# Batch 2's attention turned by VectorE and placed by DMA instead of transposed by TensorE

## What was changed

Batch 2's attention goes the way of batch 3's: VectorE turns it, 16 DMAs on the SyncE queue place it in a new tile `steps`, and `mix(2, l)` reads it there; the rows of q are written in the permuted order for it too, and the host lays out batch 2's x columns to match. TensorE's transposes of batch 2 and ScalarE's four copies of them go. Batch 2's energies move behind `mix(0, 1)`, its exponentials and normalising ahead of batch 1's copies, and banks, waits and the order on the queue follow. GpSimd rounds thirds 11 and 14 too, and the rounding of several thirds on VectorE is moved later. The FFN's halves `f_hi`, `f_lo`, `last_hi`, `last_lo` lie in `steps`.

```diff
-        last_attn = ctxT[:, LT:2 * LT, :]
+
+        steps = sb("steps", [P, NT * H], F32)
+        attn_at = [attn, attn, steps[:].rearrange("p (n h) -> p n h", n=NT), ctxT[:, LT:2 * LT, :]]
         hT = sb("hT", [P, 2, KT * L], F32)
         halves = [hT[:, i, :].bitcast(F16).rearrange("p (m k l) -> p m k l", m=2, k=KT) for i in range(2)]
         hT_hi, hT_lo = [[h[:, m, :, :] for h in halves] for m in range(2)]
-        turned_attn = hT[:, 0, :].rearrange("p (j t c) -> p j t c", t=LT, c=32)
-        last_attnT = hT[:, 1, :].rearrange("p (i k n) -> p i k n", i=4, k=NT)
+        attn_blocks = hT[:, 0, :].rearrange("p (j t c) -> p j t c", t=LT, c=32)
+
+        placed = [steps[:].rearrange("p (i k n) -> p i k n", i=4, k=NT),
+                  hT[:, 1, :].rearrange("p (i k n) -> p i k n", i=4, k=NT)]
...
-        t_bank = [e_bank, e_bank, [bank[6], bank[7], bank[2], bank[6]]]
-
-        mix_bank = [[bank[2], bank[3], bank[2], bank[3]]] * 2 + [[bank[7], bank[3], bank[2], bank[6]]] * 2
+        t_bank = [e_bank, [bank[6], bank[7], bank[2], bank[6]]]
+
+        mix_bank = [[bank[i] for i in order] for order in ([2, 3, 2, 3], [3, 2, 3, 2], [6, 7, 3, 2], [6, 7, 3, 2])]
...
-            def place_attn(half):
-
-                sp.wait_ge(attn_turned, NT)
+            def place_attn(b, half):
+
+                sp.wait_ge(attn_turned, (b - 1) * NT)
                 for i in range(2 * half, 2 * half + 2):
                     for g in range(4):
-                        sp.dma_start(last_attnT[32 * g:32 * (g + 1), i, :, :].rearrange("p k n -> p (k n)"),
-                                     turned_attn[32 * i:32 * (i + 1), 4 * g:4 * (g + 1), :, :].rearrange("p k t c -> p (k t c)")
-                                     ).then_inc(last_landed, 16)
+                        sp.dma_start(placed[b - 2][32 * g:32 * (g + 1), i, :, :].rearrange("p k n -> p (k n)"),
+                                     attn_blocks[32 * i:32 * (i + 1), 4 * g:4 * (g + 1), :, :].rearrange("p k t c -> p (k t c)")
+                                     ).then_inc(attn_landed[b - 2], 16)
...
             load_weights(7)
+            place_attn(2, 0)
+            place_attn(2, 1)
             load_xT(2)
             load_column(2)
             load_weights(8)
             load_x(3)
-            load_column(3)
             sp.dma_start(down_s[:], down_scale.rearrange("(a h) -> a h", a=1).broadcast_to([P, H])
                          ).then_inc(down_s_landed, 16)
+            load_column(3)
             load_weights(9)
             load_column(4)
+            load_column(5)
+            place_attn(3, 0)
+            load_xT(3)
+            place_attn(3, 1)
             load_weights(10)
             load_weights(11)
-            load_column(5)
-            place_attn(0)
-            load_xT(3)
-            place_attn(1)
-            load_weights(12)
             place_rows(0)
-            for t in range(13, 3 * NJ):
+            for t in range(12, 3 * NJ):
                 load_weights(t)
...
             ln_factors(0, 0)
-            round_weights(2)
+            add_magic(2)
+            subtract_magic(2)
             ln_factors(1, 0)
-            round_weights(5)
+            add_magic(5)
             ln_factors(0, 1)
             ln_factors(2, 0)
-            round_weights(8)
+            subtract_magic(5)
+            ln_factors(3, 0)
+            add_magic(8)
             pool.wait_ge(bound_done, 2)
             nc.gpsimd.tensor_tensor(bound_inv[:], bound[:], minus_half[:, 0:2], ALU.pow).then_inc(bound_done, 1)
+            subtract_magic(8)
+            add_magic(11)
+            subtract_magic(11)
             ln_factors(1, 1)
+            add_magic(14)
+            subtract_magic(14)
...
-            def turn_attn():
+            def turn_attn(b):
+                if b == NB - 1:
+
+                    dve.wait_ge(attn_landed[0], 16 * 16)
                 for n in range(NT):
-                    dve.wait_ge(attn_done, (NB - 1) * NT + n + 1)
-                    nc.vector.transpose(turned_attn[:, :, n, :], last_attn[:, n, :].rearrange("p (j c) -> p j c", c=32)
+                    dve.wait_ge(attn_done, b * NT + n + 1)
+                    nc.vector.transpose(attn_blocks[:, :, n, :], attn_at[b][:, n, :].rearrange("p (j c) -> p j c", c=32)
                                         ).then_inc(attn_turned, 1)
...
             invert_sum(1, 2)
             invert_sum(1, 3)
             subtract_magic(1)
+            x1_rows(0, 1)
+            for n in range(NT):
+                energy_max(2, n)
+                if n >= 2:
+                    invert_sum(2, n - 2)
+            invert_sum(2, 2)
+            x_parts(1)
+            invert_sum(2, 3)
+            x1_rows(0, 2)
+            x_statistics(1)
+            turn_attn(2)
             magic_numbers(4)
-            x1_rows(0, 1)
-            x_parts(1)
-            x_statistics(1)
-            x1_rows(0, 2)
-
             x1_rows(0, 3)
             magic_numbers(5)
             round_weights(3)
             x1_rows(1, 0)
-            for n in range(NT):
-                energy_max(2, n)
             magic_numbers(6)
             for l in range(3):
                 h_parts(0, l)
-            for n in range(NT):
-                invert_sum(2, n)
-            round_weights(4)
-            magic_numbers(7)
             x1_rows(1, 1)
             last = NB - 1
             for n in range(NT):
@@ -618,34 +633,35 @@
             for n in range(NT):
                 invert_sum(last, n)
             x1_rows(1, 2)
-            turn_attn()
+            turn_attn(last)
             x1_rows(1, 3)
-            round_weights(6)
+            round_weights(4)
             x_parts(2)
             x_statistics(2)
-            magic_numbers(8)
+            magic_numbers(7)
             x1_rows(2, 0)
             turn_rows(0)
+            add_magic(6)
             x1_rows(2, 1)
             x_parts(last)
             x_statistics(last)
+            subtract_magic(6)
             x1_rows(2, 2)
-            round_weights(7)
+            magic_numbers(8)
             x1_rows(2, 3)
             bound_products()
+            round_weights(7)
+            x1_rows(last, 0)
             magic_numbers(9)
-            x1_rows(last, 0)
-            scale_products()
-            add_magic(9)
-            magic_numbers(10)
             for k in range(KT):
                 copy_hT_lo(0, k)
+            scale_products()
+            magic_numbers(10)
             x1_rows(last, 1)
             x1_rows(last, 2)
             dve.wait_ge(down_s_landed, 16)
             nc.vector.tensor_scalar_mul(down_s[:], down_s[:], -0.5 / W_SHIFT).then_inc(down_s_done, 1)
             x1_rows(last, 3)
-            subtract_magic(9)
             magic_numbers(11)
...
             for n in range(NT):
                 exponentials(1, n)
+            copy_qk(2, 1)
             shift_weights(3)
             for n in range(NT):
                 normalise(1, n)
-            copy_qk(2, 1)
+
+            for n in range(NT):
+                exponentials(2, n)
+            for n in range(NT):
+                normalise(2, n)
             square_column(0)
-            square_column(1)
-
+            shift_weights(4)
             for k in range(NT):
                 copy_attnT(1, k)
-            shift_weights(4)
             shift_weights(5)
-            square_column(2)
-            for n in range(NT):
-                exponentials(2, n)
+            square_column(1)
             copy_qk(3, 0)
             copy_qk(3, 1)
-            for n in range(NT):
-                normalise(2, n)
+            square_column(2)
             shift_weights(6)
             square_column(3)
@@ -877,17 +888,15 @@
                 exponentials(3, n)
             for n in range(NT):
                 normalise(3, n)
-            for k in range(NT):
-                copy_attnT(2, k)
             for l in range(LT):
                 layernorm(0, l)
+            square_column(4)
             shift_weights(7)
-            square_column(4)
+            square_column(5)
             shift_weights(8)
-            square_column(5)
-            shift_weights(9)
             for k in range(KT):
                 copy_hT_hi(0, k)
+            shift_weights(9)
             shift_weights(10)
             scale_down(0)
...
             def energies(b):
                 pe.wait_ge(qk_done, b * 2 + 2)
                 for n in range(NT):
-                    if b == NB - 1:
+                    if b == 1:
+
+                        pe.wait_ge(attnT_done, n + 1)
+                    elif b:
                         pe.wait_ge(exp_done, (b - 1) * NT + (n + 1))
-                    elif b:
-
-                        pe.wait_ge(attnT_done, (b - 1) * NT + (n + 1))
                     mm(e_bank[n][:], qT[:, b % 2, n * P:(n + 1) * P], kT[:, b % 2, :], start=True, stop=True
                        ).then_inc(energy_filled, 1)
@@ -981,13 +988,13 @@
                 if b == 0:
```

(159 more changed lines are left out.)

## The computation

```python
def attn(xn, ctx, Wq, bq, Wk, bk):
    q = einsum("bnc,dc->bnd", ctx, Wq) + bq          # d = 128
    k = einsum("bnc,dc->bnd", ctx, Wk) + bk
    a = softmax(einsum("bnd,bmd->bnm", q, k), -1)
    return einsum("bln,bmn->blm", xn, a)             # needs a transposed
x = x + attn(layernorm(x), ctx, Wq, bq, Wk, bk)
h = layernorm(x)
# gate_w, up_w: 512x1536, down_w: 1536x512, rounded to float8_e4m3 and back
g = silu((h @ fp8(gate_w)) * gate_scale) * ((h @ fp8(up_w)) * up_scale)
x = x + (g @ fp8(down_w)) * down_scale
```

## Where the time went without the edit

| what | value |
| --- | --- |
| median of 3 runs | 347.96 us |
| the profiled execution: time, span | 347.56 us, 345.8 us |
| busy: TensorE (PE), VectorE (DVE), ScalarE (ACT), GpSimd (POOL) | 340.4, 218.6, 176.3, 131.6 us |
| granted TensorE clock, mean | 1.0 |
| PE busy of 4.90 to 92.90 us (the attention) | 88.0 us of 88.0 |
| DVE busy of 30.90 to 63.60 us, of 63.60 to 92.90 us | 27.96 of 32.70, 27.43 of 29.30 us |
| DVE busy of 92.90 to 150.00 us (FFN of batch 0) | 46.61 of 57.10 us |
| moved by DMA in the slice of 43.2 to 51.9 us | 387 GB/s |
| size of a load of a column, of xT, of x for a batch | 1024 KB each |
| chain that ended last | PE 96%, DVE 2%, DMA 1% |

### Its profile

How to read it: one execution, slowest core, us unless ns; L and a number is a source line. 1 busy time by engine, 2 the same in 40 slices (tenths; PEclk the granted TensorE clock), 3 DMA queues, 4 the chain that set the end, 5 groups by cost and what they waited for, 6 DMA issues and landing times.

```text
span 345.8 us, 4297 instructions
## 1 busy us (share of the span) xinstructions
PE 340.4 (98%) x1409; PEld 157.5 (46%) x1409; DVE 218.6 (63%) x346; ACT 176.3 (51%) x266; POOL 131.6 (38%) x94
## 2 busy tenths in 40 slices
PE   8999999999999999999999999999999999999995
PEld 5454544544444444444444444444444444444442
DVE  0699888989978888856556527654653553243246
ACT  2578769760765664634377363555823323422230
POOL 1066624075000100016069725714993029980001
PEclk9999999999999999999999999999999999999999
DMA  7999799385332002200000220000013002420003
GB/s 237 425 416 413 301 387 367 116 238 140 122 113 70 0 2 65 57 0 0 0 0 1 62 61 3 0 0 0 0 45 77 0 2 90 183 91 0 2 0 121
DMA packets 12493, 36.35 MB, mean 105 GB/s; under 512 B 2368, under 2 KB 2624, under 8 KB 10688
## 3 DMA queue, kind: packets, MB, share of 16 engines
q1 hardware_dynamic: 12192, 35.80, 29.3%
q10 hardware_dynamic: 288, 0.39, 0.3%
HBM read 26.75 MB, written 4.19 MB: 90 GB/s over the span
## 4 chain that ended last, share of the span: by engine, by line
PE 96%; DVE 2%; DMA 1%; issue 0%; DVEq 0%
PE bank L1065 24%; PE bank L1064 24%; PE bank L1013 16%; PE bank L1074 11%; PE bank L1073 11%; PE bank L964 4%; PE bank L977 4%; PE bank L992 2%; DMA ctxT<-in_ctx_cols 1%; DVE attnT L745 1%; DVE attnT L740 1%; PE bank L1056 0%; DVEq L739 0%
## 5 line engine op out<-in xcount | busy, mean ns | idle before, releaser
L657 DVE SCALAR_TENSOR_TENSOR attn<-bank,scales,attn 128x512 f32<-128x512 f32 x48 | 36.0, 749 | 73.9 <-PE bank L1065 71.3
L1064 PE MATMUL bank<-hT,gate_q 128*128 128x512 f16 x192 | 72.8, 379 | 0.0
L1065 PE MATMUL bank<-hT,gate_q 128*128 128x512 f16 x192 | 72.8, 379 | 0.0
L1064 PE MATMUL bank<-hT,up_q 128*128 128x512 f16 x192 | 72.8, 379 | 0.0
L1065 PE MATMUL bank<-hT,up_q 128*128 128x512 f16 x192 | 72.8, 379 | 0.0
L903 ACT ACTIVATE f_hi<-attn 128x512 f16<-128x512 f32 x46 | 29.0, 630 | 82.1 <-DVE attn L657 82.1
L1073 PE MATMUL bank<-down_q,f_hi 128*128 (+1 forms) x184 | 69.7, 379 | 0.0
L1074 PE MATMUL bank<-down_q,f_lo 128*128 (+1 forms) x184 | 69.7, 379 | 0.0
L662 DVE TENSOR_TENSOR f_lo<-attn,f_hi 128x512 f16<-128x512 f32 x46 | 44.2, 961 | 29.9 <-ACT f_hi L903 29.9
L900 ACT ACTIVATE attn<-bank,scales 128x512 f32<-128x512 f32 x48 | 32.7, 681 | 42.4 <-PE bank L1065 42.3
L343 POOL TENSOR_TENSOR magic<-magic,raw 128x1024 f32<-128x1024 f32 x18 | 44.5, 2474 | 15.0 <-ACT raw L768 13.4
(11 more groups left out here) (94 smaller groups left out, 403.8 us busy)
## 6 DMA issues: line engine op xcount, KB each, us to landing
raw<-in_w_all SPq DMA_DIRECT2D x18, 512.0 KB, 6.8
column<-in_w_cols SPq DMA_DIRECT2D x6, 1024.0 KB, 10.9
x_all<-in_x_rows SPq DMA_DIRECT2D x4, 1024.0 KB, 12.2
xT<-in_x_cols SPq DMA_DIRECT2D x4, 1024.0 KB, 8.5
ctxT<-ctxT SPq DMA_DIRECT2D x64, 64.0 KB, 2.0
out_x<-x_all SPq DMA_DIRECT2D x12, 256.0 KB, 2.0
ctxT<-in_ctx_cols SPq DMA_DIRECT2D x7, 256.0 KB, 6.7
hT<-hT SPq DMA_DIRECT2D x16, 64.0 KB, 3.1
```

The lines of the kernel that those rows point to most:

```text
L657: nc.vector.scalar_tensor_tensor(fused[:, q, :], gu_bank[q][1][:], col(scales, j * 2 + (IT + q)), silu[:, q, :], ALU.mult, ALU.mult).then_ ...
L1064: mm(dst[:], lhsT, hT_hi[b % 2][:, k, :], start=(k == 0), stop=False)
L1065: t = mm(dst[:], lhsT, hT_lo[b % 2][:, k, :], start=False, stop=(k == KT - 1))
```

## Timing with the edit

Slower: a run takes 6.0% more time than it did.

The changed kernel takes 368.12 us (median of 6 runs, 367.51 to 370.51) against 347.85 us (347.13 to 348.62) before: a ratio of 1.0597, 95% interval 1.0564 to 1.063, or 20.3 us more. The profiled execution has a span of 365.7 us against 345.8 us. The granted TensorE clock has a mean of 0.986, and was 1.0.

A forecast was written before the change was run, and what follows sets the result against it. The prediction took TensorE to bound the kernel until the tail. Minus 1.8 us (transposes), plus 2 (late mix(1, 0)), plus 8 (wait for mix(3, 0)) made about 8.2 us more: 356.2 us, range 350.5 to 360.5.

The forecast's parts named there:

- batch 2's transposes gone from TensorE: Attention stage: the 16 transposes of batch 2 leave TensorE, which gains about 1.8 us.
- VectorE's turn delays batch 1's copies: Attention stage: batch 2's turn on VectorE ends near 42.3 us, ScalarE copies afterwards, mix(1, 0) starts about 2 us late.
- The queue holds the columns: SyncE queue: sixteen placements delay the loads, column(3) lands near 66 us, TensorE waits some 8 us for mix(3, 0).
- Nothing else follows from the late columns: After the wait ahead of mix(3, 0): implied only, the sum ends at plus 8 us with no further term.
- The rounding moved to GpSimd is off the path.: Rounding moved from VectorE to GpSimd: claimed to be off the path, with no term in the sum.

## Looking back

### Why the prediction was wrong

The prediction said 356.2 us and at most 360.5; measured were 368.12. The direction and the first half were right. The sum broke off too early.

**The main cause.** Sixteen placements of batch 2, at the head of the one SyncE queue, hold it for 10.08 us. The columns behind them land late, ScalarE squares them ahead of batch 3's exponentials, and TensorE waits 8.03 us for batch 3's attention. With the placements moved behind six loads and nothing else changed, the kernel took 359.47 us and not 368.12, and that wait was gone. It is the largest single cause and not the only one. The prediction had this cause near its measured size, and not the others. The other large one is GpSimd's rounding, which holds VectorE while TensorE waits for it. Counted from the kernel before of each comparison, the loss falls from 20.3 us to 11.9 with the queue mended (8.4 us); to 6.7 with thirds 11 and 14 back on VectorE (5.2 us); to 3.6 with third 8 kept clear of VectorE's instructions (3.0 us); and to 1.8 with the scales put back ahead of hT's low half (1.8 us). The rest are waits of 3.4 us less the 1.75 us gained. The shares depend on this order of mending: with the queue left as changed, thirds 11 and 14 back on VectorE gave 3.8 us.

**The prediction's first term, batch 2's transposes gone from TensorE, minus 1.8 us.** Right: sixteen matmuls fewer, 1.75 us.

**VectorE's turn delays batch 1's copies, plus 2 us.** Right in mechanism; TensorE waits 1.4 us for ScalarE's copies. The turn ended at 41.6 us, near the 42.3 us that were added up.

**The queue holds the columns, plus 8 us.** Right step by step: queue held to 51.7 us (forecast 53), column(3) at 67.29 us (66), exponentials at 69.20 us (68), placement at 75.24 us (74), TensorE waiting 8.03 us (8).

**Nothing else follows from the late columns.** This was implied, and wrong. Ahead of batch 2's third mix group TensorE waits 0.95 us more, for a row that stands on VectorE behind the sums of batch 3's late exponentials. Behind the 8.03 us the granted clock was 0.50 for some 4 us, and batch 3's mix took 16.39 us and not 13.90: 2.5 us. The Trainium skill, page TensorE: Matmul & The Clock Gate (Part 1), has the clock fall to 1.2 GHz after an idle stretch; the trace agrees, with 0.50 behind the 8.03 us and 1.00 before.

**"The rounding moved to GpSimd is off the path."** This is the step that failed: the prediction put the two thirds, 11 and 14, at nothing. GpSimd had time, but a rounding step of VectorE that starts inside GpSimd's sum or subtraction over a third takes 3.25 us and not 1.22. In the changed kernel TensorE waits 7.2 us for VectorE in batch 0's FFN, and it waited for nothing there before; with the two thirds back on VectorE and nothing else changed, 3.4 us. Two thirds taken from VectorE, 4.9 us of work, leave it no freer: in the kernel before, with these two moved alone, it was busy for 82% of that stage up to 138 us and not 80%, and the time grew by 1.5 us. In the changed kernel, with the queue mended, they cost 5.2 us. And third 8, rounded by GpSimd all along, was moved by the change to where VectorE makes hT's low half (the float16 remainders of batch 0's second layernorm): the four differences took 4.65 us and not 2.49, just ahead of the first FFN matmul. TensorE, late already, waited 0.19 us for them; with the queue mended it waited 2.1 us.

**The order on VectorE ahead of the FFN** was not read at all. The scales and third 10's magic numbers went behind hT's low half, and with them ScalarE's table load and first silu, which starts 6.5 us behind the first FFN matmul in the changed kernel and 1.9 us behind it before. With the scales and magic numbers put back ahead, and the rest mended, the time fell from 351.95 to 349.67 us (1.8 us, each counted from its own kernel before). Part of that is again GpSimd's hold: beside its subtraction the scales had taken 2.04 us and not 0.22.

### What to carry to other kernels

Before a block of DMA issues goes onto a shared queue, count its issue time (0.63 us each here), and find which engine waits, ahead of urgent work, for what stands behind it. Work moved to an engine with idle time is not free where the two engines hold each other; the same instruction with two lengths in the trace is the sign. A sum that ends at the largest wait is half a sum: the late start has to be followed through the next stage, in each engine's own order.

### What the runs showed of the hardware

- VectorE's rounding steps and differences, when they start inside GpSimd's sum or subtraction over a third, end about one length of their own after it: 3.25 us for 1.22, 4.64 us for 2.49 (four). A product on 12 columns took 2.04 us for 0.22 there. Not every instruction is held: one that reads a matmul's bank took its usual 0.74 us at 124.20 us, inside GpSimd's subtraction of 123.70 to 126.50 us. VectorE's busy time counts the waiting.
- After 8.03 us without work TensorE ran at 0.50 of its clock for the next 4 us or so. Shorter waits did both: in the changed kernel those of 2.21 and 2.61 us in the FFN left the clock at 1.00; with the queue mended, both thirds back and third 8 kept clear of VectorE's instructions, a wait of 2.25 us, behind one of 0.5 us, was followed by 0.50 (104 to 106 us). There the other executions had a mean clock of 0.999 or 1.0 and the same span (350.0 to 350.2 us), so what this stretch cost is not shown.
- Sixteen small DMAs held the queue by their issues: placements of 64 KB took 10.08 us to issue, 0.63 us each, and landed 2.0 us (median) after issue. 64 KB in 0.63 us is 104 GB/s, where the page before shows 387 GB/s for the loads at that time.
